# Causal attention on pairs of heads, one on each half of the partitions

## The chip, the cores and the metric

The kernel runs on one core of a Trainium2 chip. The core has five engines with queues of their own: PE (TensorE, matrix products into PSUM; its weight loads are listed as PEld), DVE (VectorE), ACT (ScalarE), POOL (GpSimd) and SP (SyncE, which here issues the DMAs). They meet through semaphores alone. The metric is the device time of one execution in microseconds. A profiled execution gives the start and the duration of each instruction, and the clock that the throttle granted to PE (1.00 is the 2.4 GHz level, 0.50 the 1.2 GHz level).

## The reference

Two transformer layers over one sequence of S = 2048 tokens and D = 128 features, each with an attention and a feed-forward part, both modulated. The change touches the two causal attentions with H = 16 heads of 8 features, the second with a linear bias by distance:

```python
qkv = (xn @ qkv_w + qkv_b).reshape(b, s, 3, H, HD)              # HD = 8
scores = jnp.einsum('bhqd,bhkd->bhqk', q, k) / np.sqrt(HD)
scores = jnp.where(causal[None, None], -jnp.inf, scores)
attn_w = jax.nn.softmax(scores, axis=-1)
attn = jnp.einsum('bhqk,bhkd->bhqd', attn_w, v)
attn = attn.reshape(b, s, d) @ out_w + out_b
```

The rest (a fixed-point recurrence, a gelu layer, an attention over experts with 128-token heads, two expert layers, layer norms) stays as it is.

## The kernel before

Activations are kept transposed, features on the 128 partitions and tokens along the free dimension. An attention is three blocks with barriers between them: `qkv`, `attention`, `attention_out`.

`qkv` splits each q and k value into three bf16 parts (h, m, l) and stores them as 48 rows per head in DRAM, so that one bf16 matmul over 48 rows has nearly fp32 accuracy. ACT copies v to `v_all` (L529).

`attention` treats one head at a time. A head's q and k are loaded to partitions 0 to 47 of `qb` and `kb`, 16 rows of constants follow (positions, and in the rows from `MROW` the negated row maximum of each query as two bf16 parts), and partitions 64 to 127 are zeroed once on POOL (L234, L236). There are three buffers, so loads run two heads ahead. A head has two passes:

- Maxima. For each of 16 query tiles, *pieces* of up to 512 keys (40 per head): PE multiplies into one of three banks `p1` (L316), adds the causal mask on a diagonal piece by a second matmul with the identity (L317), and DVE takes the maximum along the row (L262). When 12 tiles are done ("a") and again for the last 4 ("b"), DVE negates the maximum (L276), POOL splits it in two bf16 parts, PE turns it into rows (L324), DVE copies these out of PSUM (L271), and SP moves them by DMA into the rows of `qb` (L184).
- Scores, transposed. For each block of 512 queries and each two key tiles (a *group*, 20 per head) PE writes two matmuls to two banks of `s2` (L333), with masks (L334); the maximum is subtracted inside the product through the constant rows. ACT takes the exponential of up to 1024 columns at once (L291). For each two groups, four fp32 matmuls, one per key tile and each on its own strip of 32 output partitions, add `v` times probabilities into `acc` (L349). A ninth row of ones in `vb` gives the sums. At the end of a query block ACT copies `acc` out (L294), and SP stores it at the end of the head.

The maxima of the next head are spread between the scores of this one: `items_after` gives the number of pieces that PE issues behind each group and each value step. Heads 0 to 14 run in loops of three (`Fori`) on every engine. The order on each queue is fixed; an engine whose next instruction is not ready waits.

`attention_out` brings the four strips of all heads back as [128, S] (13 heads of them already during the last heads), adds the strips on DVE and POOL (L586, L601, L604), inverts the sums, sends these through DRAM to 16 partitions, spreads them over the heads' partitions on PE (L631), multiplies (L610), projects (L636), adds the bias on ACT (L622) and the residual on DVE (L614), in four rounds of 512 columns.

Of the kernel before, what the change touches and what calls it, by code (L numbers as in the profile page):

```python
# [12 lines left out]
F32 = mybir.dt.float32  # L13
# [30 lines left out]
QB = 512  # L44
NT = S//P

# [3 lines left out]
MROW = 52  # L50
NEG = -3.0e38


def pieces():

    return [(i, k, min(QB, P*(i+1)-k)) for i in range(NT) for k in range(0, P*(i+1), QB)]
PIECES = pieces()
N_PIECE = len(PIECES)
A_TILES = 12
A_LAST = sum(1 for i, _, _ in PIECES if i < A_TILES)  # L60

def slot_items(first):

    out = []
    for n in range(N_PIECE):
        if n == 6 and not first: out.append(("turn_b", None))
        if n == A_LAST+6: out.append(("turn_a", None))
        out.append(("piece", n))
    return out
N_ITEM = N_PIECE+2  # L70
P1_BANKS = 3
ITEM_PRICE = 64
LAG = -0.04

def item_count(n, k):

    return k if isinstance(n, int) and n == 0 else n*N_ITEM-1+k

def item_bank(first, k): return (k if first else k+N_ITEM-1)%P1_BANKS

def groups():

    out = []
    for c in range(S//QB):
        for j in range(0, 4*c+4, 2):
            out.append((c, [(t, max(0, P*(t-4*c))) for t in (j, j+1)]))
    return out
GROUPS = groups(); N_GROUP = len(GROUPS)
N_PAIR = N_GROUP//2
PAIRS_DONE = [sum(c+1 for c in range(b+1)) for b in range(4)]  # L90

def group_cols(g):

    (_, ts) = GROUPS[g]
    w = [QB-f for _, f in ts]
    return [0, w[0]], w, sum(w)

EARLY = H-3


def load_parts(sp, o_dram, strips, sums, h0, h1, signal):


    rows = slice(HD*h0, HD*h1)
    for g in range(4):
        signal(sp.dma_start(sums[rows, g, :], o_dram[h0:h1, g, HD, :].rearrange("h (e s) -> h e s", e=8)), None)
    for g in range(4):
        signal(sp.dma_start(strips[rows, g, :], o_dram[h0:h1, g, 0:HD, :]), g)


def items_after():


    steps = []
    for s in range(2, N_GROUP+2):
        steps.append(((s, "scores"), group_cols(s%N_GROUP)[2]))
        if s%2: steps.append(((s, "pv"), 4*QB))
    works = [ITEM_PRICE+(PIECES[x][2] if kind == "piece" else P) for kind, x in slot_items(False)]
    counts, done, taken, mine, theirs = {}, 0, 0, 0, 0
    for at, work in steps:  # L120
        mine += work/sum(w for _, w in steps)
        while taken < len(works) and theirs < mine-LAG:
            theirs += works[taken]/sum(works)
            taken += 1
        counts[at], done = taken-done, taken
    counts[steps[-1][0]] += len(works)-taken
    return counts

ITEMS_AFTER = items_after()


def attention(nc, tag, c, q_rows, k_rows, q_const, k_const, v_all, ident, mask_q, mask_k, o_dram, strips, sums):
# [5 lines left out]
    with ExitStack() as ctx:  # L138
        sb = lambda n, s, d: ctx.enter_context(nc.sbuf_tensor(tag+n, s, d))
        sem = c.semaphores.of(tag)  # L140
        ps = lambda n, s, d: ctx.enter_context(nc.psum_tensor(tag+n, s, d))
        qb = sb("qb", [P, 3, S], BF16); kb = sb("kb", [P, 3, S], BF16)
        vb = sb("vb", [P, 3, NT, 32], F32)
        probs = sb("probs", [P, 4, 2*QB], F32)
        o_sb = sb("o_sb", [P, 3, S], F32)
        pmax = sb("pmax", [P, NT, 4], F32)
        negmax = sb("negmax", [P, NT], F32)
        zeros = sb("zeros", [P, QB], BF16)
        nothing = sb("nothing", [P, A_TILES], F32)
        split_a = sb("split_a", [P, 2, A_TILES], BF16); split_b = sb("split_b", [P, 2, NT-A_TILES], BF16)  # L150
        turned_a = sb("turned_a", [2*A_TILES, P], BF16); turned_b = sb("turned_b", [2*(NT-A_TILES), P], BF16)
        p1 = ps("p1", [P, P1_BANKS, QB], F32)
        s2 = ps("s2", [P, 2, 2*QB], F32)
        acc = ps("acc", [P, QB], F32)
        s_load = [sem(f"heads_loaded{i}") for i in range(3)]
        s_zero = sem("buffers_zeroed"); s_pmax = sem("pmax_set"); s_item = sem("p1_filled"); s_free = sem("p1_read")
        s_nm = sem("negmax_ready"); s_split = sem("negmax_split")
        s_ma = sem("max_rows_a"); s_mb = sem("max_rows_b")
        s_scores = sem("scores_ready"); s_exp = sem("probs_ready"); s_pv = sem("pv_done"); s_evac = sem("out_copied")
        s_out = sem("out_stored"); s_v = sem("v_ready"); s_early = sem("first_heads_back")  # L160
        block = ctx.enter_context(nc.Block())
        A = A_TILES; B = NT-A_TILES

        BIAS = 2
        def turned(n, part):

            if part == "b": return item_count_next(n, 6 if not (isinstance(n, int) and n == H-1) else 0)+1
            first = isinstance(n, int) and n == 0
            return item_count(n, [k for k, _ in slot_items(first)].index("turn_a"))+1
        def item_count_next(n, k): return (n+1)*N_ITEM-1+k  # L170
        def last_pair(n): return BIAS+(n+1)*N_PAIR

        @block.sync
        def _(sp):
# [30 lines left out]
            with sp.Fori(1, (H-1)//3) as it:  # L205
                for j in range(3): slot(it*3+j, j)
# [1522 lines left out]
```

## Time and profile before

| | |
|---|---|
| median of three runs | 2414.3 us (2374.29 to 2422.13) |
| span of the profiled execution | 2408.5 us |
| mean granted clock of PE | 0.906 |
| busy share of the span | PE 87%, DVE 59%, ACT 44%, POOL 6% |
| attention, block start to last output column, layers 0 and 1 | 534.1 and 534.4 us |

The span runs from the first to the last instruction; for the profiled execution the span is the only time that is given. Matmuls are pipelined, and the listed duration of one is from its start to its last result, so the time that a matmul occupies PE is read from the distance of starts. A DMA row on SP is the time to issue it, not to move the data.

### The profile page before, as it was taken

What the parts mean: (1) busy time and instruction counts of PE and PEld (TensorE: products, weight loads), DVE (VectorE), ACT (ScalarE), POOL (GpSimd) and SP (SyncE); (2) the same over time, 40 slices, a digit from 0 to 9 for tenths busy, and PEclk for the clock granted to TensorE, in tenths of its full rate; (3) what the DMA queues carried; (4) which work ended last, traced back from release to release, by engine and by line L of the source; (5) the groups of instructions that cost most, each with busy time, mean ns of one, the idle gap of its engine ahead of it and who ended that gap; (6) DMA issues with size and microseconds to landing.
All of it is one profiled execution on the core that took longest, in us unless ns stands there. A gap on an engine that the chain in (4) does not pass through costs nothing. (4 is left out here: it accounts for less than half of the span.)

```text
span 2408.5 us, 34150 instructions
## 1 busy us (share of the span) xinstructions
PE 2102.1 (87%) x10606; PEld 1028.7 (43%) x10716; DVE 1418.1 (59%) x2936; ACT 1063.9 (44%) x1657; POOL 134.3 (6%) x230
## 2 busy tenths in 40 slices
PE   6499999994887699799999888499999994689998
PEld 4133333331323423577775333133333331366665
DVE  3577777782592444655566634577778771344443
ACT  2166666663333323244432133166666663233332
POOL 0300000000000000000000000300000000011110
PEclk9799999997697756999999998699999997699999
DMA  2401111122001002100000000401111131111110
GB/s 75 126 20 28 29 31 33 31 53 59 0 0 30 12 0 71 53 1 1 1 1 1 1 0 1 131 15 33 30 34 28 28 70 42 33 61 52 40 61 18
DMA packets 41811, 80.19 MB, mean 33 GB/s; under 512 B 9888, under 2 KB 28376, under 8 KB 38104
## 3 DMA queue, kind: packets, MB, share of 16 engines
q1 hardware_dynamic: 41728, 79.14, 12.4%
q8 instruction: 45, 0.74, 0.1%
q14 instruction: 38, 0.31, 0.0%
HBM read 51.26 MB, written 27.59 MB: 33 GB/s over the span
## 5 line engine op out<-in xcount | busy, mean ns | idle before, releaser
L262 DVE TENSOR_REDUCE att_pmax<-att_p 128x1 f32<-128x512 f32 (+3 forms) x1280 | 702.1, 604 | 203.6 <-PE att_p L317 109.5
L291 ACT ACTIVATE att_probs<-att_s 128x1024 f32<-128x1024 f32 (+2 forms) x640 | 543.2, 894 | 341.8 <-PE att_s L334 197.6
L316 PE MATMUL att_p<-att_kb,att_qb 128*128 128x512 bf16 (+3 forms) x1188 | 382.3, 356 | 73.7 <-POOL att_zeros L242 57.6
L333 PE MATMUL att_s<-att_qb,att_kb 128*128 128x512 bf16 (+3 forms) x1262 | 350.9, 348 | 16.5 <-DMA att_qb<-att_turned_a 8.9
L349 PE MATMUL att_acc<-att_probs,att_vb 128*32 128x512 f32 (+3 forms) x2560 | 340.1, 542 | 0.2
L316 PEld LDWEIGHTS att_p<-att_kb,att_qb 128*128 128x128 bf16 x1280 | 113.0, 98 | 389.7 <-DVE att_pmax L262 281.0
L1418 DVE TENSOR_TENSOR exp_hidden<-exp_silu,exp_b_ps 128x512 f32<-128x512 f32 x128 | 88.0, 687 | 159.3 <-PE exp_b_ps L1331 157.0
L1133 ACT ACTIVATE moa_probs<-moa_s_ps,moa_negmax 128x512 f32<-128x512 f32 x128 | 87.8, 697 | 200.8 <-DVE moa_negmax L1103 200.8
L333 PEld LDWEIGHTS att_s<-att_qb,att_kb 128*128 128x128 bf16 x1280 | 117.7, 98 | 129.5 <-ACT att_probs L291 40.6
L1382 ACT ACTIVATE exp_silu<-exp_a_ps 128x512 f32<-128x512 f32 x128 | 76.5, 598 | 175.8 <-PE exp_a_ps L1331 175.8
L1074 PE MATMUL moa_acc<-moa_turned,values 128*128 128x128 f32 x1024 | 142.2, 282 | 4.8 <-DVE moa_turned L1093 3.0
L1052 PE MATMUL moa_s_ps<-keys,queries 128*128 128x512 f32 (+3 forms) x352 | 126.1, 482 | 14.2 <-PEq L945 12.4
L1074 PEld LDWEIGHTS moa_acc<-moa_turned,values 128*128 128x128 f32 x1024 | 124.0, 191 | 31.2 <-DVE moa_turned L1093 25.4
L1344 PE MATMUL exp_o_ps<-exp_hidden,exp_wo_sb 128*128 128x512 f32 x256 | 113.7, 592 | 0.0
L317 PE MATMUL att_p<-consts_bf 128*128 128x128 bf16 x512 | 112.6, 223 | 0.4 <-DVE att_pmax L262 0.4
L334 PE MATMUL att_s<-consts_bf 128*128 128x128 bf16 x512 | 98.8, 221 | 0.9 <-issue 0.9
L294 ACT ACTIVATE att_o_sb<-att_acc 128x512 f32<-128x512 f32 x128 | 76.4, 597 | 23.8 <-PE att_acc L349 23.8
L349 PEld LDWEIGHTS att_acc<-att_probs,att_vb 128*32 128x32 f32 x2560 | 50.6, 108 | 84.3 <-issue 61.1
L1101 DVE TENSOR_REDUCE moa_pmax<-moa_s_ps 128x1 f32<-128x512 f32 x128 | 82.1, 682 | 3.8 <-PE moa_s_ps L1056 3.0
L465 ACT ACTIVATE ln_squares<-ln_centred 128x512 f32<-128x512 f32 x36 | 22.5, 626 | 139.1 <-DVE ln_centred L441 139.1
L1109 DVE TENSOR_REDUCE moa_total<-moa_sums 128x1 f32<-128x4 f32 x32 | 5.0, 157 | 121.4 <-ACT moa_probs L1133 121.4
L1052 PEld LDWEIGHTS moa_s_ps<-keys,queries 128*128 128x128 f32 x352 | 57.0, 193 | 39.0 <-issue 28.2
(229 smaller groups left out, 2695.6 us busy)
## 6 DMA issues: line engine op xcount, KB each, us to landing
o_parts<-att_o_sb SPq DMA_DIRECT2D x128, 72.0 KB
exp_gates<-gate_rows SPq DMA_DIRECT2D x8, 1024.0 KB, 5.8
strips<-o_parts SPq DMA_DIRECT2D x8, 832.0 KB
att_kb<-k_rows SPq DMA_DIRECT2D x32, 192.0 KB, 2.9
att_qb<-q_rows SPq DMA_DIRECT2D x32, 192.0 KB, 3.3
band<-near_band SPq DMA_DIRECT2D x8, 512.0 KB, 4.2
exp_w_sb<-in_L_ffn_w SPq DMA_DIRECT2D x16, 256.0 KB, 2.8
q_rows<-qkv_part_h SPq DMA_DIRECT2D x6, 512.0 KB, 4.7
```

The lines of the kernel that those rows point to most:

```text
L262: dve.tensor_reduce(pmax[:, i, k0//QB:k0//QB+1], p1[:, bank, 0:w], AX.X, ALU.max).then_inc(s_free, 1)
L291: act.activation(probs[:, g%4, 0:w], s2[:, g%2, 0:w], ACT.Exp).then_inc(s_exp, 1)
L316: mm = pe.matmul(p1[:, bank, 0:w], qb[:, u, i*P:(i+1)*P], kb[:, u, k0:k0+w], start=True, stop=True)
L317: if diagonal: mm = pe.matmul(p1[:, bank, w-P:w], ident[:, :], mask_q[:, :], start=False, stop=True, skip_group_check=True)
L333: mm = pe.matmul(s2[:, g%2, a:a+n], kb[:, u, t*P:(t+1)*P], qb[:, u, c*QB+f:(c+1)*QB], start=True, stop=True)
L334: if diagonal: mm = pe.matmul(s2[:, g%2, a:a+P], ident[:, :], mask_k[:, :], start=False, stop=True, skip_group_check=True)
L349: mm = pe.matmul(acc[strip:strip+32, f:QB], vb[:, u, t, :], probs[:, g%4, at[j]:at[j]+w[j]], start=st, stop=last, skip_group_check=True)
L1052: mm = pe.matmul(s_ps[:, k, a - k0:z - k0], q, keys[:, which, a:z], start=(a == k0), stop=True, skip_group_check=True)
L1074: mm = pe.matmul(acc[:, i % 2, 0:P], values[:, 4 * k + j, :], turned[:, k, j * P:(j + 1) * P], start=(k == 0 and j == 0), stop=(k == C - 1 ...
L1133: act.activation(probs[:, i % 2, k * QB:(k + 1) * QB], s_ps[:, k, :], ACT.Exp, bias=negmax[:, i % 2:i % 2 + 1], accum_out=sums[:, i % 2, k ...
L1344: mm = pe.matmul(o_ps[:, b, :], wo_sb[:, u, f, :], hidden[:, b % 2 * F + f, :], start=False, stop=True, skip_group_check=True)
L1418: dve.tensor_tensor(hidden[:, b % 2 * F + f, :], silu[:, k % 4, :], b_ps[:, k % 2, :], ALU.mult).then_inc(s_hidden, 1)
```

## The change

Two heads, 2n and 2n+1, are treated as a pair. Head 2n lies on partitions 0 to 63 of `qb` and `kb` and head 2n+1 on 64 to 127 (`HALF`), so a matmul of maxima or scores uses 64 rows of PE. Masks, whose identity has 128 rows, become two matmuls of 64 rows each. The maxima are negated, split, turned and moved for each pair and block of 512 queries (a *chunk*, 32 in all) for both heads at once. A *unit* of scores is one key tile for both heads, on two banks, and one exponential; a value step takes two units, with the four strips of `acc` as two heads times even and odd key tiles, 9 rows each. `qkv` writes v straight to `vb`, for all heads, so POOL no longer copies v; nothing is zeroed but a small tile. All loops are unrolled, and `order_of_work` writes down one order for PE, one for ACT and one for SP's transfers, by a plan with a time for each step: of what can start within 150 ns of the earliest, it prefers turns, then pieces, then scores, then value steps. Pairs 1 to 7 take the query blocks in the order 3, 2, 1, 0. The projection moves into the same block: strips of a chunk are stored after each chunk, brought back when the last pair's chunk is done, sums are added and turned on PE, inverted on DVE, spread on POOL, widened on PE, then multiplied, projected and added as before.

```diff
+CHUNKS = [(n, c) for n in range(N_PAIR) for c in chunk_order(n)]
+PIECES = [(n, c, i, k0, min(QB, P*(i+1)-k0), h) for n, c in CHUNKS for i in range(4*c, 4*c+4)
+          for k0 in range(0, P*(i+1), QB) for h in range(2)]
+UNITS = [(n, c, t) for n, c in CHUNKS for t in range(4*c+4)]
...
+def order_of_work():
+    HOP, NEAR_ENOUGH, LANDING = 200, 150, 4000
+    moves = [(0.0, "load", n) for n in range(3)]
...
+        soonest = min(offers)[0]
+        start, _, kind = min((o for o in offers if o[0] <= soonest+NEAR_ENOUGH), key=lambda o: o[1])
...
+            rows[turn] = vector+2600
+            moves.append((vector, "rows", turn))
...
+            if e in PAIR_ENDS and PAIR_ENDS[e]+3 < N_PAIR: moves.append((pe, "load", PAIR_ENDS[e]+3))
...
+            def load(n):
+                u = n%3
+                if n >= 3: sp.wait_ge(s_scores, LAST_UNIT[CHUNKS[4*(n-3)+3]]+1)
+                for h in range(2):
+                    for dst_rows, rows, const in ((kb, k_rows, k_const), (qb, q_rows, q_const)):
+                        sp.dma_start(dst_rows[HALF*h:HALF*h+NROW, u, :], rows[2*n+h, :, :]).then_inc(s_load[u], 16)
+                        sp.dma_start(dst_rows[HALF*h+NROW:HALF*h+HALF, u, :], const(2*n+h)).then_inc(s_load[u], 16)
+            def max_rows(k):
+                n, b = CHUNKS[k]
+                if k >= 2: sp.wait_ge(s_rows[k%2], 32*(k//2))
+                sp.wait_ge(s_free, RING_NO["turn", k]+1)
+                for h in range(2):
+                    sp.dma_start(qb[HALF*h+MROW:HALF*h+MROW+2, n%3, b*QB:(b+1)*QB], turned[8*h:8*h+8, k%2, :]).then_inc(s_rows[k%2], 16)
...
+            for kind, x in MOVE_ORDER:
+                if kind == "load": load(x)
+                elif kind == "rows": max_rows(x)
+                elif kind == "store": store(x)
+                else: bring_back(x)
...
+                pool.tensor_copy(spread[:, :, :, :], inverse[:, :].rearrange("p (k h) -> p k h", k=4).unsqueeze(3).to_broadcast([P, 4, H, HD])).then_inc(s_spread, 1)
+                pool.tensor_tensor(strips[:, 0, cols], strips[:, 0, cols], strips[:, 1, cols], ALU.add).then_inc(s_both, 1)
...
+                    if k >= 2 and FIRST_PIECE[n, b] == x: dve.wait_ge(s_nm, k-1)
+                    dve.tensor_reduce(pmax[:, k%2, h, i-4*b, k0//QB:k0//QB+1], p1[:, bank, 0:w], AX.X, ALU.max).then_inc(s_free, 1)
...
+                    act.wait_ge(s_scores, x+1)
+                    if x >= N_PROBS: act.wait_ge(s_pv, (x-N_PROBS)//2+1)
+                    act.activation(probs[:, x%N_PROBS, :, 0:w], s2[:, x%2, :, 0:w], ACT.Exp).then_inc(s_exp, 1)
...
+            def piece(x, at):
+                n, b, i, k0, w, h = PIECES[x]
+                bank, u = at%P1_BANKS, n%3
+                if x%PIECES_A_PAIR == 0: pe.wait_ge(s_load[u], 128*(n//3+1))
+                room(at)
+                mm = pe.matmul(p1[:, bank, 0:w], qb[head(h), u, i*P:(i+1)*P], kb[head(h), u, k0:k0+w], start=True, stop=True)
+                if k0+w == P*(i+1):
+                    for part in range(2):
+                        mm = pe.matmul(p1[:, bank, w-P:w], c.ident_halves[head(h), part, :], c.mask_q[head(h), part, :], start=False, stop=True, skip_group_check=True)
+                mm.then_inc(s_item, 1)
...
+            def scores(e):
...
+                if t == 0: pe.wait_ge(s_rows[k%2], 32*(k//2+1))
+                if e >= 2: pe.wait_ge(s_exp, e-1)
+                for h in range(2):
+                    mm = pe.matmul(s2[:, e%2, h, 0:w], kb[head(h), u, t*P:(t+1)*P], qb[head(h), u, b*QB+f:(b+1)*QB], start=True, stop=True)
+                if t >= 4*b:
+                    for part in range(2):
+                        for h in range(2):
+                            mm = pe.matmul(s2[:, e%2, h, 0:P], c.ident_halves[head(h), part, :], c.mask_k[head(h), part, :], start=False, stop=True, skip_group_check=True)
...
+                for e in (2*p, 2*p+1):
+                    t = UNITS[e][2]
+                    f, w = unit_cols(e)
+                    for h in range(2):
+                        strip = 64*h+32*(t%2)
+                        mm = pe.matmul(acc[strip:strip+HD+1, f:QB], vb[:, 2*n+h, t, :], probs[:, e%N_PROBS, h, 0:w],
+                                       start=(t == 0 or (t == 1 and b > 0)), stop=(t >= 4*b+2), skip_group_check=True)
...
+            for j in range(1, NB):
+                if j > 1: add_sums(j)
+                widen(j)
+                project(j)
...
-                    act.activation(v_all[:, 4 * v:4 * v + 4, :], v_ps[:, v % 2, :].rearrange("p (t d) -> p t d", t=4),
-                                   ACT.Copy).then_inc(s_vcopy, 1)
+                    for k in range(4):
+                        copy = act.activation(vb[:, :, 4 * v + k, 0:HD], v_ps[:, v % 2, k * D:(k + 1) * D].rearrange("p (h e) -> p h e", h=H), ACT.Copy)
+                    copy.then_inc(s_vcopy, 1)
```

## Rows read from the trace of the kernel before

**Rows 1.** The page: span, busy shares, ACT's exponentials, a DMA with its median landing time.

```profile
span 2408.5 us, 34150 instructions
...
PE 2102.1 (87%) x10606; PEld 1028.7 (43%) x10716; DVE 1418.1 (59%) x2936; ACT 1063.9 (44%) x1657; POOL 134.3 (6%) x230
...
L291 ACT ACTIVATE att_probs<-att_s 128x1024 f32<-128x1024 f32 (+2 forms) x640 | 543.2, 894 | 341.8 <-PE att_s L334 197.6
...
att_qb<-q_rows SPq DMA_DIRECT2D x32, 192.0 KB, 3.3
```

**Rows 2.** Busy us by stretch: PE, PEld, DVE, ACT, POOL, granted clock, DMA share, GB/s.

```profile
87.37:100.39 13.02, 0.00 (x0) 0.00 (x0) 0.11 (x1) 1.28 (x1) 12.67 (x7) 0.50 0.38 81
100.39:578.00 477.61, 459.26 (x3065) 171.33 (x3120) 360.87 (x704) 306.70 (x384) 17.64 (x80) 0.98 0.16 33
209.90:238.47 28.57, 28.09 (x193) 10.74 (x196) 22.66 (x45) 19.19 (x24) 1.11 (x5) 1.00 0.15 29
578.00:621.42 43.42, 16.13 (x18) 4.84 (x18) 13.29 (x15) 2.75 (x4) 4.49 (x1) 0.54 0.12 33
1526.39:2060.78 534.39, 477.19 (x3083) 176.79 (x3138) 374.40 (x720) 310.75 (x389) 34.80 (x87) 0.93 0.16 34
...
1100.00:1140.00 40.00, 39.36 (x249) 30.60 (x250) 24.15 (x58) 15.78 (x44) 0.00 (x0) 1.00 0.00 1
```

**Rows 3.** PE in order of time: start us, us, line, operation, count.

```profile
212.94 0.22 PE L334 MATMUL att_s<-consts_bf 128*128 128x128 bf16 x1
213.00 0.22 PE L333 MATMUL att_s<-att_qb,att_kb 128*128 128x128 bf16 x1
213.05 0.22 PE L334 MATMUL att_s<-consts_bf 128*128 128x128 bf16 x1
...
215.35 0.59 PE L333 MATMUL att_s<-att_qb,att_kb 128*128 128x512 bf16 x2
215.78 0.38 PE L316 MATMUL att_p<-att_kb,att_qb 128*128 128x512 bf16 x1
216.09 1.05 PE L349 MATMUL att_acc<-att_probs,att_vb 128*32 128x512 f32 x8
217.07 0.45 PE L316 MATMUL att_p<-att_kb,att_qb 128*128 128x512 bf16 x2
```

**Rows 4.** Groups of one head, 209.90 to 238.47, by shape: busy us, mean ns.

```profile
L349 PE MATMUL att_acc<-att_probs,att_vb 128*32 128x512 f32 x56 | 10.6, 604 | 0.0
```

**Rows 5.** DVE in order of time, head 0's maxima.

```profile
100.90 12.26 DVE L262 TENSOR_REDUCE att_pmax<-att_p 128x1 f32<-128x128 f32 x24 [13.33 <-PE att_p L317]
```

**Rows 6.** POOL in order of time, start of the block, the first of two alike.

```profile
87.54 5.21 POOL L234 MEMSET att_qb<- 64x6144 bf16 x1
```

**Rows 7.** SP's issues in order of time: last of eight load issues, and a maxima-rows pair.

```profile
90.56 0.42 SPq L178 DMA_DIRECT2D att_qb<-in_q_const  x1
...
126.57 1.26 SPq L184 DMA_DIRECT2D att_qb<-att_turned_b  x2
```

**Rows 8.** All engines in order of time, `attention_out` of layer 0.

```profile
600.45 4.49 POOL L586 TENSOR_TENSOR strips<-strips 128x2048 f32<-128x2048 f32 x1 [44.36 <-DMA strips<-o_parts]
...
612.12 2.08 PE L636 MATMUL out_out_ps<-strips,w_out 128*128 128x512 f32 x2
...
616.24 0.69 DVE L610 TENSOR_TENSOR strips<-strips,out_bcast_ps 128x512 f32<-128x512 f32 x1 [0.53 <-PE out_bcast_ps L631]
...
620.67 0.75 DVE L614 SCALAR_TENSOR_TENSOR h<-attended,consts,h 128x512 f32<-128x512 f32 x1 [0.96 <-ACT attended L622]
```

**Rows 9.** ACT in order of time, `qkv` of layer 0.

```profile
60.12 0.58 ACT L529 ACTIVATE v_all<-qkv_v_ps 128x512 f32<-128x512 f32 x1
61.37 0.63 ACT L532 ACTIVATE qkv_part_m<-qkv_rest 128x512 bf16<-128x512 f32 x1 [0.67 <-DVE qkv_rest L517]
```

**Rows 10.** Groups of the whole span: busy us, mean ns.

```profile
L1317 POOL TENSOR_TENSOR exp_gated<-h,exp_gates 128x512 f32<-128x512 f32 x32 | 41.7, 1306 | 230.2 <-DVE exp_gated_low L1402 204.0 <-DMA exp_wo_sb<-in_L_ffn_wo 26.2
L1140 ACT ACTIVATE queries<-moa_acc 128x128 f32<-128x128 f32 x32 | 8.9, 277 | 1.2 <-PE moa_acc L1074 1.2
```

More of the change, by code:

```diff
@@ L50 @@
 MROW = 52
+HALF = 64
 NEG = -3.0e38
[L54 to L70, printed above, removed]
@@ L71 @@
-P1_BANKS = 3
[L72 to L127, printed above, removed]
@@ L129, with chunk_order @@
-ITEMS_AFTER = items_after()
-def attention(nc, tag, c, q_rows, k_rows, q_const, k_const, v_all, ident, mask_q, mask_k, o_dram, strips, sums):
+P1_BANKS = 3
+N_PROBS = 6
+def chunk_order(n):
+    return [0, 1, 2, 3] if n == 0 else [3, 2, 1, 0]
+CHUNKS = [(n, c) for n in range(N_PAIR) for c in chunk_order(n)]
+CHUNK_NO = {x: k for k, x in enumerate(CHUNKS)}
+PIECES = [(n, c, i, k0, min(QB, P*(i+1)-k0), h) for n, c in CHUNKS for i in range(4*c, 4*c+4)
+          for k0 in range(0, P*(i+1), QB) for h in range(2)]
@@ new lines, in bring_back @@
+            def bring_back(b):
+                k = CHUNK_NO[N_PAIR-1, b]
+                cols = slice(b*QB, (b+1)*QB)
+                for parity in range(2): sp.wait_ge(s_out[parity], 16*copies(k, parity))
+                for half in range(2):
+                    parts = o_dram.rearrange("n (h r) s -> (n h) r s", h=2)[:, 32*half:32*half+HD+1, cols]
+                    sp.dma_start(strips[:, half, cols], parts[:, 0:HD, :]).then_inc(s_back[b], 16)
+                    sp.dma_start(sums[:, half, cols], parts[:, HD, :]).then_inc(s_back[b], 16)
@@ L307, in _ @@
+            for j in range(1, NB): project(j)
         @block.tensor
         def _(pe):
[L309 to L320 removed]
@@ L352, in body @@
-            def body(m, u, more=True):
-                un = (u+1)%3
-                coming = iter(enumerate(slot_items(False)) if more else ())
-                def items(count):
-                    for _, (k, (kind, x)) in zip(range(count), coming): item(m+1, un, k, kind, x, False)
-                for s in range(2, N_GROUP+2):
-                    if s < N_GROUP: scores(m, u, s)
-                    elif more: scores(m+1, un, s-N_GROUP)
-                    items(ITEMS_AFTER[s, "scores"])
-                    if s%2:
-                        pv(m, u, (s-3)//2)
-                        items(ITEMS_AFTER[s, "pv"])
-                    if s == 2 and not more: last_turn()
@@ new lines, in add_sums, with widen @@
+            def add_sums(j):
+                b = FINAL[j]
+                pe.wait_ge(s_back[b], 64)
+                if j: pe.wait_ge(s_inv, j)
+                for k in range(4):
+                    for half in range(2):
+                        mm = pe.matmul(p1[:, 0, k*H:(k+1)*H], sums[:, half, b*QB+k*P:b*QB+(k+1)*P], c.ident[0:H, 0:H],
+                                       start=(half == 0), stop=(half == 1), skip_group_check=True)
+                mm.then_inc(s_total, 1)
+            def widen(j):
+                pe.wait_ge(s_spread, j+1)
+                if j: pe.wait_ge(s_norm, j)
+                for k in range(4):
+                    mm = pe.matmul(p1[:, 1, k*P:(k+1)*P], spread[:, k, :, :].rearrange("p h e -> p (h e)"), c.ident[:, :], start=True, stop=True)
+                mm.then_inc(s_wide, 1)
```

489 lines of the change are left out of this document (210 added, 279 removed).

## The prediction

> **What bounds the kernel now.** I read the page's engine shares first, then the busy table by stretch, then one head instruction by instruction. Over the whole span PE is busy 87%, DVE 59% and ACT 44% [rows 1]; that is an average over many stages, so the stretches decide. The two attention stages, from the start of their block to the last output column, take 534.1 us (87.37 to 621.42, the sum of three windows) and 534.4 us [rows 2], 44% of the span. In the steady state a head takes 28.57 us, in which PE is busy 28.09, DVE 22.66 and ACT 19.19, at granted clock 1.00, the 2.4 GHz level [rows 2]. PE is the bound: it idles half a microsecond per head, and ACT's idle time ahead of its exponentials, 341.8 us over both stages, is a wait for PE's scores [rows 1].
>
> The head can be rebuilt from PE's start times. Two 512-column bf16 matmuls start 0.43 us apart (215.35 to 215.78), so one costs 0.215; a 128-column one costs 0.055 (212.94, 213.00, 213.05) [rows 3]. A probability-times-value step of eight records (four 512-column fp32 matmuls in two passes, one on each 32-column strip) occupies 216.00, where the bf16 one ahead of it ends (215.78+0.215), to 217.07: 1.07 to 1.09 us [rows 3]. The eight passes take 1.05 us together and 0.60 each [rows 3, 4], so four strips run at once. Per head: maxima 24 x 0.215 + 16 diagonal x (0.134 + 0.055 for the mask) = 8.2; scores the same 8.2; ten value steps 10.9; zeroing and two turns 0.6. That is 27.9 of 28.57; 0.65 is weight loads and gaps.
>
> **The change part by part.** (a) *Matmuls on 64 rows.* A head's q and k fill 64 partitions, and head pairs sit on the two halves, in different banks. Whether two halves run together no row of before shows. Bounds: as the four strips do (one price for both) [rows 3], or one after the other (two prices). I take together, since the nearest row has a divided array at work at once. In their own sentences: the Trainium skill, page "TensorE: Matmul & The Clock Gate", Part 3, has a table in which four row tiles gave 3.07x, not 4x. By that an overlapped stretch would cost an estimated 1.3 times as much; no run here shows it yet.
>
> Scores of a pair: 24 full units 5.2, 16 diagonal 2.1, and the masks, whose number doubles (each in two halves of 64 rows): 64 x 0.055, overlapped 1.8 or not 3.5, I take 2.6; together 9.9. Maxima: 48 full pieces are 10.3 in series. The written order puts the second head's piece directly behind the first's in 150 of 320 cases (counted in the order that the new code writes), which saves 0.47 x 5.15 = 2.4. The 32 diagonal pieces (4.3) and their 64 masks (3.5) I take in series, because a head's masks stand between its piece and the partner's: 15.7. Ends: 13.0 with every full piece overlapped, 18.1 with none.
>
> (b) *Value steps.* Four strips are now two heads times two tiles: 20 steps per pair as before, but four of them carry only 256 and 128 columns: 16 x 1.09 + 4 x 0.67 (0.43 of streaming and the same 0.24 around it) = 20.1. Turns with their change of form 1.2, zeroing 0.4, gaps twice 0.65 = 1.3. PE per pair: 15.7+9.9+20.1+2.9 = **48.6**; 45.1 at best, 59.2 with no overlap. Now it is 57.1 for two heads.
>
> (c) *DVE.* Head 0 of before runs on DVE's pace alone: 24 pieces, 9984 columns, in 12.26 us [rows 5]. 34816 columns and 80 pieces of a pair are between 40.9 (by pieces) and 42.8 (by columns); four maxima and four copies at 0.2 each, and some semaphore hops, make **44**. So DVE comes within 10% of PE and is the floor of this change. ACT: exponentials 543.2/32 heads = 17.0 [rows 1], 34 per pair, and four evacuations instead of eight at 0.6: 36.4, covered. I take 48.5 per pair.
>
> (d) *Around the loop.* PE's first 11 us in a block run on DVE's pace and leave PE half idle: +5. So pieces to last column: 8 x 48.5 + 5 = 393, against 477.6 [rows 2]: **-84.6**. The drain, 12 steps behind the last piece, is inside PE's 388.
>
> (e) *Start of the block.* 13.0 us pass before the first piece, on POOL's zeroing (two at 5.21) [rows 2, 6]. Of it 0.7 stays; then eight load issues, 3.7 us (87.37 to 91.0), and 3.3 to land [rows 1, 7] set the start: 7. **-6.0**.
>
> (f) *Projection inside.* After the last evacuation 43.4 us pass now [rows 2]: store, new block, sums, a trip through DRAM, an add of 4.49 on POOL, four rounds of about 4 [rows 8]. After: the first chunk goes through under cover of the loop. For the others a round is sums, reciprocal, spread on POOL, widening on PE, product, projection, each step waiting for the last. With PE at a granted 0.54, nearly always the 1.2 GHz level [rows 2], 512 fp32 columns take 2.1 us, DVE's product 0.69 and its last step 0.75, ACT's copy between them like the product [rows 8], POOL's 512 columns 1.3 [rows 10], the small steps some 0.5 each: 4.5 for the second chunk, 7.5 for the third and fourth, 1.5 at the end = 21. Meanwhile the last chunk is stored and fetched; its fetch is behind another fetch on SP, some 12 us, which adds about 1: 22. **-21.4**; between -29 (rounds of 5) and -13 (of 10).
>
> (g) *Projections of q, k, v.* One ACT copy of 0.58 [rows 9] becomes four strided ones of a quarter each; ACT's 128-column copies elsewhere take 0.28 [rows 10], four of them 1.1. It lies where ACT waits 0.67 for DVE [rows 9]: at most +0.5 for each of four, half hidden: **+1**. If the cover were gone, +2.
>
> (h) *SP's queue.* At a pair's end the load of the pair three ahead (eight issues, 3.7 us) stands in front of the next pair's first maxima rows, which take about 1.3 more to issue [rows 7]. In the written order PE has two value steps and some seven pieces in that gap, 3.6 to 5 us, so 0 to 3.5 us at five boundaries; the chunks behind have 13 or more pieces as cover. DVE works on from the ring meanwhile for three banks, 1.8 us. I count 1 us a boundary, inside 48.5's rounding and the (d) sum, and price the rest below. Straight code takes the place of loops; the stage at 1100 to 1140 us is straight too, and PE is busy 39.36 of 40 there at 12 matmuls and weight loads per us [rows 2]. The pair needs some 18 per us, which no row shows: nothing if fetch keeps up, else in the first rival.
>
> Sum for a layer: -84.6 - 6.0 - 21.4 + 1 = -111; two layers -222. The profiled execution is known by its span of 2408.5 [rows 1]; 2186.5 is the span after. The median of the runs shown, 2414.3, lies 5.8 above that span: **2192**.
>
> **The rivals.** *PE and DVE in lock-step.* Two engines with 48 and 44 us of work share three banks and a fixed order; each stall of one (SP's rows late, a unit late by one ACT hop, instruction supply) is a stall of the other. For it: before, with 28.1 against 22.7, there was slack of 6 us per head, now 4 us per pair. Against: the order gives pieces half a pair of lead over the scores. Price: 53 per pair, +36 a layer, 2264. In a sentence of its own: the skill's 3.07x of 4 would, on some 10 us of overlapped work a pair, cost 3 us a pair, 2240, which falls in this case.
>
> *No overlap.* The change then doesn't do what it is for: 59.2 per pair is slower than now (57.1), and only (e) and (f) are left, with the smaller value steps: 8 x 10.7 = 86 of the 111 are lost: 2363. Against it: the strips [rows 3].
>
> *Slower.* No overlap, and each change from one half of the rows to the other is charged like a change of form: the surplus of a value step, 1.09 - 0.853 of streaming, is 0.24 for two changes, 0.12 each. The order has 174 changes of half per pair: 21 us, 80 per pair, 8 x 31.5 - 111 = +141 a layer, 2696. It turns to a loss from 0.02 us a change on. Against it: 512- and 128-column matmuls with new weights follow each other here at 0.215 and 0.055 with nothing lost [rows 3], but none of them changes rows.
>
> **How the numbers follow.** Forecast 0.64 (2120 to 2235, pairs of 44.5 to 51), lock-step 0.21, no overlap 0.10, slower 0.05. A range of 2120 to 2310 holds the forecast and nearly all of lock-step; its low end is DVE's floor (44 to 44.5 per pair: -64 on 2192, and a few us of (f)). 2% is about what a measurement of this kernel tells from no change (its three runs lie 2% apart). Faster by more: the first two cases and a third of the no-overlap case, 0.88; within 2%: 0.07; slower: 0.05.
>
> **What would show it.** Right: score records of two halves that start together, so that a full unit with both heads takes 0.22 us of PE and not 0.43; a pair in 45 to 51 us with DVE busy over 85%; the first piece 7 us after the first load's issue; some 22 us from the last evacuation to the end. Wrong: halves one after the other; PE idle on the rows' DMA for more than 2 us at pair boundaries; DVE idle over 15% in the middle; or a granted clock well below 1.00 in the loop, which I assumed to stay as it is.

## The result, and the profile after

The changed kernel takes 2271.72 us (median of 4 runs, 2244.67 to 2297.23) against 2394.3 (2374.04 to 2422.13). The ratio is 0.9465, 95% interval 0.9437 to 0.9492: 5.35% faster, where 2192 us was predicted. The profiled execution takes 2248.31 us, its span is 2246.5.

One thing has to be known to read these times: of the stages between the two attentions, which the change doesn't touch, one or another runs at the 1.2 GHz level in some executions and at 2.4 in others, so that 864 to 921 us pass there (905.0 in the profiled execution of before, 875.4 after), and the ratio above compares the faster executions of both kernels, not the medians. So the attention's own stage, from the first load's issue to the last column out, is what is compared below: 534.05 us before, 464.4 after in layer 0, 534.39 and 469.2 in layer 1. The forecast for a stage was 423.

The page of the changed kernel: span, shares, ACT's exponentials, and PE's scores with their idle time ahead (answers to [rows 1]).

```profile
span 2246.5 us, 32170 instructions
...
PE 1960.8 (87%) x11916; PEld 992.8 (44%) x11918; DVE 1397.3 (62%) x2930; ACT 1016.3 (45%) x1617; POOL 107.5 (5%) x206
...
L297 ACT ACTIVATE att_probs<-att_s 128x1024 f32<-128x1024 f32 (+3 forms) x640 | 539.5, 898 | 313.5 <-PE att_s L332 214.3
...
L332 PE MATMUL att_s<-att_qb,att_kb 64*128 64x512 bf16 (+3 forms) x1280 | 290.7, 374 | 35.0 <-DMA att_qb<-att_turned 31.6
```

The busy table by stretch, with the columns of [rows 2]: start to first piece, first piece to last evacuation, one pair, from the last maxima to the last evacuation, the projection, and the whole of layer 1.

```profile
86.77:94.37 7.60, 0.00 (x1) 0.11 (x2) 0.00 (x0) 1.28 (x1) 1.18 (x3) 0.50 0.88 181
94.37:527.48 433.11, 402.02 (x3682) 146.51 (x3683) 358.36 (x709) 282.51 (x353) 16.55 (x68) 0.92 0.14 39
249.60:301.60 52.00, 49.13 (x458) 17.51 (x455) 44.55 (x89) 35.25 (x46) 1.61 (x8) 0.93 0.15 42
504.07:527.48 23.41, 22.50 (x229) 10.38 (x228) 3.09 (x7) 17.59 (x24) 4.08 (x6) 1.00 0.23 74
527.48:551.19 23.71, 15.32 (x58) 10.42 (x56) 5.43 (x8) 2.07 (x4) 3.66 (x4) 0.63 0.20 62
1426.58:1895.79 469.21, 419.90 (x3738) 158.59 (x3739) 363.82 (x717) 285.97 (x357) 21.40 (x75) 0.89 0.15 42
```

The start (7.6 us, 7 forecast) and the projection (23.7, 22 forecast) came as expected. The loop between them took 433.1 us instead of 393: there lies what is missing. The pair in the third row takes 52.0, PE is busy 94% of it and DVE 86%, and the granted clock is 0.93, not 1.00. Over the whole loop it is 0.92, where it was 0.98 before [rows 2]: by these shares an estimated 69 of the 433.1 us pass at 0.50 (0.08 x 433.1 / 0.5), against 19 of 477.6 before.

PE in order of time, pieces and scores of two heads (answers to [rows 3]).

```profile
303.81 0.39 PE L316 MATMUL att_p<-att_kb,att_qb 64*128 64x512 bf16 x2
304.04 0.38 PE L332 MATMUL att_s<-att_qb,att_kb 64*128 64x512 bf16 x2
304.25 0.38 PE L316 MATMUL att_p<-att_kb,att_qb 64*128 64x512 bf16 x1
304.25 0.59 PE L332 MATMUL att_s<-att_qb,att_kb 64*128 64x512 bf16 x2
```

Each of the first two rows is two matmuls of 512 columns, one on each half; the next pair starts 0.23 and 0.21 us later, where one matmul alone took 0.215 before. The halves work at once, at the price of one, and not only in two matmuls of a kind: at 304.25 a piece and a score start together. (The Trainium skill, page "TensorE: Matmul & The Clock Gate", Part 3, has 3.07 times for four row tiles; with two tiles this trace shows the full factor.)

All engines around a pair boundary, here the one from pair 1 to pair 2 (SPq is SP's issue of DMAs).

```profile
220.74 0.32 SPq L208 DMA_DIRECT2D att_kb<-k_rows  x1
...
224.10 0.42 SPq L209 DMA_DIRECT2D att_qb<-in_q_const  x1
224.57 0.42 SPq L219 DMA_DIRECT2D o_parts<-att_o_sb  x1
225.10 1.28 SPq L215 DMA_DIRECT2D att_qb<-att_turned  x2
229.07 1.03 PE L332 MATMUL att_s<-att_qb,att_kb 64*128 64x512 bf16 x3 [3.72 <-DMA att_qb<-att_turned]
229.73 1.02 ACT L297 ACTIVATE att_probs<-att_s 128x1024 f32<-128x1024 f32 x1 [8.16 <-PE att_s L332]
```

SP issues the eight loads, then a store, and only then the next pair's first maxima rows, at 225.10, although DVE had turned them out of PSUM by 222.75. PE has run through its other work and idles 3.72 us for them. The busy table around that stall:

```profile
225.00:228.00 3.00, 0.35 (x3) 0.16 (x3) 1.43 (x3) 0.00 (x0) 0.00 (x0) 0.72 0.97 206
228.00:230.80 2.80, 1.73 (x10) 0.74 (x10) 0.62 (x2) 1.07 (x2) 0.00 (x0) 0.50 0.00 0
230.80:234.20 3.40, 3.40 (x24) 1.06 (x24) 2.76 (x5) 3.19 (x4) 0.00 (x0) 0.66 0.20 77
234.20:237.60 3.40, 3.39 (x33) 1.03 (x32) 3.21 (x6) 2.48 (x3) 0.00 (x0) 1.00 0.00 0
```

After three almost idle microseconds the granted clock is at 0.50, the 1.2 GHz level, and it is back at 1.00 by 234.2: the stall is paid a second time, in matmuls at half speed. Over both layers the scores' idle time for the rows is 31.6 us (the page's row above).

### The profile page after: what moved, and what is told of

Its sections match the earlier page's. It is cut to its first block and busy times, and to the rows that moved or that the text cites. A ratio compares the mean times of both kernels' runs of the same rounds, so it can differ in the third digit from the quotient of the medians.

```text
span 2246.5 us, 32170 instructions
## 1 busy us (share of the span) xinstructions
PE 1960.8 (87%) x11916; PEld 992.8 (44%) x11918; DVE 1397.3 (62%) x2930; ACT 1016.3 (45%) x1617; POOL 107.5 (5%) x206
## 5 line engine op out<-in xcount | busy, mean ns | idle before, releaser
L297 ACT ACTIVATE att_probs<-att_s 128x1024 f32<-128x1024 f32 (+3 forms) x640 | 539.5, 898 | 313.5 <-PE att_s L332 214.3
L316 PE MATMUL att_p<-att_kb,att_qb 64*128 64x512 bf16 (+3 forms) x1280 | 362.2, 380 | 70.7 <-DMA att_qb<-in_q_const 47.5
L332 PE MATMUL att_s<-att_qb,att_kb 64*128 64x512 bf16 (+3 forms) x1280 | 290.7, 374 | 35.0 <-DMA att_qb<-att_turned 31.6
L351 PE MATMUL att_acc<-att_probs,vb 128*9 128x512 f32 (+3 forms) x2560 | 312.1, 541 | 0.0
L316 PEld LDWEIGHTS att_p<-att_kb,att_qb 64*128 64x128 bf16 x1280 | 100.7, 95 | 367.7 <-DVE att_pmax L263 314.2
L319 PE MATMUL att_p<-consts_bf 64*128 64x128 bf16 x1024 | 132.1, 230 | 0.0
L332 PEld LDWEIGHTS att_s<-att_qb,att_kb 64*128 64x128 bf16 x1280 | 86.7, 96 | 75.3 <-DMA att_qb<-att_turned 34.5
L319 PEld LDWEIGHTS att_p<-consts_bf 64*128 64x128 bf16 x1024 | 87.9, 101 | 26.6 <-issue 7.7
L336 PE MATMUL att_s<-consts_bf 64*128 64x128 bf16 x1024 | 95.8, 219 | 0.0
L336 PEld LDWEIGHTS att_s<-consts_bf 64*128 64x128 bf16 x1024 | 68.9, 95 | 20.0 <-issue 0.9
```

What stands on the lines that cost most here:

```text
L297: act.activation(probs[:, x%N_PROBS, :, 0:w], s2[:, x%2, :, 0:w], ACT.Exp).then_inc(s_exp, 1)
L316: mm = pe.matmul(p1[:, bank, 0:w], qb[head(h), u, i*P:(i+1)*P], kb[head(h), u, k0:k0+w], start=True, stop=True)
L319: mm = pe.matmul(p1[:, bank, w-P:w], c.ident_halves[head(h), part, :], c.mask_q[head(h), part, :], start=False, stop=True, skip_group_chec ...
L332: mm = pe.matmul(s2[:, e%2, h, 0:w], kb[head(h), u, t*P:(t+1)*P], qb[head(h), u, b*QB+f:(b+1)*QB], start=True, stop=True)
L336: mm = pe.matmul(s2[:, e%2, h, 0:P], c.ident_halves[head(h), part, :], c.mask_k[head(h), part, :], start=False, stop=True, skip_group_chec ...
L351: mm = pe.matmul(acc[strip:strip+HD+1, f:QB], vb[:, 2*n+h, t, :], probs[:, e%N_PROBS, h, 0:w], start=(t == 0 or (t == 1 and b > 0)), stop= ...
```

## The experiments

Stage is layer 0's time from the first load's issue to the last column; a pair runs from the evacuation of its first chunk (ACT's copy of `acc`) to that of the next pair's. Behind them stand the untouched time between the two attentions and the whole of the same profiled execution. "Plan" names the times that the planner of the order reckons with.

| kernel | stage | pairs 1 to 6 | between | us |
|---|---|---|---|---|
| changed kernel | 464.4 | 51.1 52.0 50.3 52.0 46.6 51.1 | 875.4 | 2248.3 |
| load behind the rows | 446.7 | 46.6 49.9 46.6 50.9 47.6 51.1 | 920.3 | 2256.2 |
| half of the maxima | 451.2 | 50.5 50.8 51.1 51.0 44.9 46.5 | 868.2 | 2210.2 |
| load behind, half of the maxima | 425.9 | 44.8 47.6 44.8 47.4 44.9 46.5 | 920.5 | 2208.4 |
| two banks | 572.6 | 66.8 64.4 65.4 64.0 61.9 62.9 | 876.3 | 2462.2 |
| load behind, plan: rows 4000 | 457.9 | 49.2 51.0 51.0 50.0 49.2 51.0 | 871.5 | 2225.0 |
| load behind, plan: true DVE | 444.4 | 47.4 in all | 919.5 | 2238.5 |
| load behind, plan: both | 444.2 | 47.7 in all | 864.4 | 2187.9 |
| plan: both, load in front | 467.8 | 53.4 54.0 52.9 53.6 47.7 47.7 | 906.7 | 2279.8 |
| load behind, plan: both, half of the maxima | 416.0 | 44.9 in all | 869.1 | 2139.8 |
| load behind, plan: both, idle work | 443.6 | 47.7 in all | 916.9 | 2243.9 |

### The load in SP's queue

```diff
-            if e in PAIR_ENDS and PAIR_ENDS[e]+3 < N_PAIR: moves.append((pe, "load", PAIR_ENDS[e]+3))
+            if e in PAIR_ENDS and PAIR_ENDS[e]+3 < N_PAIR: moves.append((pe+8000, "load", PAIR_ENDS[e]+3))
```

> The load of the pair three ahead is issued some 8 us later, behind the maxima rows of the next pair's first chunk; nothing else changes. Theory A (at five pair boundaries of a layer SP issues eight load DMAs ahead of the rows, PE stands still for about 3 us there and then runs 6.8 us at granted clock 0.5): each of these boundaries gives back 4 to 5 us, 40 to 50 us for both layers, about 2200 us. Rival B (PE and DVE in lock-step over three banks; the wait for the rows only shows up where DVE would hold PE anyway, as at the boundary from pair 6 to pair 7, which has no load and yet takes 51.1 us from store to store): at most 10 us less, 2235 or more.

The whole time, 2257.7 us (median of 4, 2251.68 to 2262.29), looks like theory B. But all of it that was lost again lies between the attentions: 920.3 us there against 875.4. The stages took 446.7 and 451.3 us, 17.7 and 17.9 less: 35.6 for both, between the two theories. All engines at the same boundary:

```profile
216.36 1.27 SPq L215 DMA_DIRECT2D att_qb<-att_turned  x2
...
219.15 1.94 ACT L297 ACTIVATE att_probs<-att_s 128x1024 f32<-128x1024 f32 x2 [4.05 <-PE att_s L332]
...
221.97 0.43 SPq L208 DMA_DIRECT2D att_kb<-k_rows  x1
```

ACT waits 4.05 us instead of 8.16. The edit gave back 7.3 us up to pair 1's first evacuation (111.7 to 104.4 from the stage's start), and 4.5, 2.1, 3.7 and 1.1 in pairs 1 to 4. Of the six pairs, three now take 46.6 to 47.6, the others still 49.9 to 51.1, as the last one did before the edit too, without any load at its boundary. So a second cause holds there. The busy table of a longer pair and of a shorter one in this run:

```profile
238.60:288.50 49.90, 48.04 (x458) 17.63 (x455) 44.57 (x89) 35.25 (x46) 1.62 (x8) 0.97 0.16 44
192.00:238.60 46.60, 45.77 (x455) 16.70 (x454) 44.15 (x89) 35.11 (x45) 1.62 (x8) 1.00 0.17 47
```

DVE's time is nearly the same in both. The longer one has 1.9 us of idle PE instead of 0.8, and a granted clock of 0.97 instead of 1.00.

### Which engine sets the pace

```diff
-                    dve.tensor_reduce(pmax[:, k%2, h, i-4*b, k0//QB:k0//QB+1], p1[:, bank, 0:w], AX.X, ALU.max).then_inc(s_free, 1)
+                    dve.tensor_reduce(pmax[:, k%2, h, i-4*b, k0//QB:k0//QB+1], p1[:, bank, 0:w:2], AX.X, ALU.max).then_inc(s_free, 1)
```

> DVE takes the maximum of every second column of a piece (the maxima of the other columns are left out), so a piece costs it about half; PE's work is unchanged. Theory A (DVE sets the pace only while pair 0 starts up): first piece to last evacuation of a layer falls by 10 to 20 us, the steady pair by 1 us or less from its 51.3. Rival B (DVE's pace is felt in every pair through the ring of banks): the steady pair falls to 47 us or under, 35 us or more a layer.

Each theory was right in its place. The four pairs with a load at their boundary stay at 50.5 to 51.1; the two without one fall from 46.6 and 51.1 to 44.9 and 46.5. First piece to last evacuation fell by 14.6 us (433.1 to 418.5).

```diff
-P1_BANKS = 3
+P1_BANKS = 2
+PLAN_BANKS = 3
...
-        room = freed[len(freed)-P1_BANKS] if len(freed) >= P1_BANKS else 0
+        room = freed[len(freed)-PLAN_BANKS] if len(freed) >= PLAN_BANKS else 0
...
```

> The ring of maxima uses two banks instead of three, with the order of all engines unchanged. Theory A (the ring has slack but at the boundaries): a pair gets 1 to 3 us longer, 20 to 50 us for both layers. Rival B (PE and DVE are in lock-step and three banks only just hold): 5 us a pair or more, over 80 us for both layers.

Theory B, by far: a pair takes 61.9 to 66.8 us, the stage 108 us more. The busy table of one pair with two banks: PE is busy 82% and DVE 71%, neither is the bound; they wait for each other.

```profile
288.80:353.20 64.40, 52.77 (x452) 17.03 (x451) 46.02 (x88) 36.24 (x45) 1.62 (x8) 0.92 0.13 34
```

The two single edits together:

> Both single changes at once: the load behind the rows, and DVE reducing every second column (the maxima of the others are left out). Alone they took 17.7 and 13.2 us off layer 0's stage (464.4 to 446.7 and 451.2). Theory C (one boundary holds two waits, one behind the other: SP's load ahead of the rows, and a stretch of the written order in which PE issues pieces at DVE's pace; taking one away leaves the other and the fall of the granted clock): together more than the sum, all pairs at 45 to 47 us, the stage at 405 to 420 us, both layers some 95 us under the changed kernel. Rival (two separate costs): their sum, the stage at about 433 us. Theory B's end (lock-step is a property of two equally loaded engines, and the order has no weak place): with DVE at half load the load's place no longer matters, the stage stays at 446 to 451.

38.5 us off the stage, against 30.9 for the sum of the two: more than the sum, less than theory C asked for (405 to 420). The boundary holds two waits that partly cover each other, but pairs of 47.6 and 47.4 are left between those of 44.8.

### The plan behind the order

The planner's own prices were next. It reckons 115 ns + 1.042 a column for a piece on DVE, 47.1 us a pair with turns; in the trace pieces of 512 columns start 0.60 us apart and those of 128 columns 0.21 (listed with 0.28), and DVE is busy for 44.6 us of a pair. And it reckons 2600 ns from DVE's copy to the rows in place, where the boundary above shows 1.28 of issue and 2.7 of landing.

```diff
-            vector = max(vector, pe+HOP)+115+1.042*w
+            vector = max(vector, pe+HOP)+156+0.875*w
...
-            rows[turn] = vector+2600
+            rows[turn] = vector+4000
```

The rows' time alone (with the load behind), then both, then DVE's price alone:

> The load behind the rows, and the planner reckons 4000 ns from DVE's copy of the turned maxima to the rows in place instead of 2600 (the trace has 1.3 us of issue and 2.7 of landing); the order on PE and ACT is written anew by it. Theory C: scores no longer stand ahead of rows that aren't there, the alternation of 46.6 and 50 us pairs that was left goes to a steady 47 to 49, layer 0's stage to 436 to 442 us. Rival B: within 3 us of 446.7.

> As the plan with 4000 ns for the rows, and a piece costs DVE 156 ns + 0.875 ns a column in the plan (the traces' durations: 0.27 us for 128 columns, 0.604 for 512) instead of 115 + 1.042. The plan then has 44.6 us of DVE work a pair, not 47.1, so that PE asks for pieces no slower than DVE takes them. Theory C (the loss lies in the order): pairs of 46 to 47.5 us, layer 0's stage at 420 to 430 us, 70 to 85 us less than the changed kernel over both layers. Rival B (two engines of 45 us each in lock-step cannot do better): within 5 us of 446.7 for the stage.

> The load behind the rows and the true price of a piece on DVE in the plan (156 + 0.875 a column), but 2600 ns for the rows as in the changed kernel. So far layer 0's stage took 446.7 us with neither, 457.9 with the 4000 ns alone and 444.2 with both. Theory F (what costs is a plan that believes DVE slower than it is: it reserves 47.1 us a pair and hands PE its pieces too late): steady pairs of 47 to 48 us and the stage at 441 to 447. Rival (it needs the true time of the rows as well, or scores stand ahead of rows that are not there): pairs of 49 to 51 and the stage at 447 to 458.

The first was a miss: 457.9, 11 us worse. Told that rows come later, the plan puts more pieces ahead of the next scores (127 instead of 122 ahead of pair 1's). That this is the cause isn't shown: the order with both prices has 126 there, and its pairs are shorter. With both, all pairs take 47.7, but the stage, 444.2, is only 2.5 under the kernel with the load alone: by the numbers set down, rival B. (In layer 1 it took 441.9 against 451.3.) DVE's price alone gives 47.4 and 444.4, as theory F said; with it the rows' time no longer matters. The whole time of the version with both is 2191.66 us (median of 4; 2187.86 to 2237.25), ratio to before 0.9247 (0.9206 to 0.9288): the best version that computes everything, though by its stages the one with DVE's price alone, run once, is its equal.

The same pair of that version and, with the order unchanged, of the one with half of the maxima; the second row of each is the start, up to pair 1's first evacuation.

```profile
241.80:289.50 47.70, 46.27 (x455) 17.03 (x454) 44.42 (x89) 35.40 (x46) 1.62 (x8) 1.00 0.17 46
86.82:194.10 107.28, 93.79 (x721) 33.01 (x721) 87.40 (x173) 52.68 (x63) 4.03 (x17) 0.80 0.23 50
```

```profile
227.10:272.00 44.90, 44.36 (x455) 16.56 (x454) 27.48 (x90) 35.09 (x45) 1.61 (x8) 1.00 0.18 49
87.54:182.20 94.66, 80.87 (x721) 30.50 (x721) 54.59 (x174) 52.42 (x64) 4.00 (x17) 0.88 0.26 57
```

> The version with the true plan, with DVE reducing every second column (the maxima of the others are left out), order unchanged. Theory B in what is left of it (with the order mended, two engines with 45 us of work each still cost each other 2.7 us in a pair of 47.7): pairs at 45 us, the stage about 20 us shorter (424). Rival (PE and its order alone give 47.7): pairs within 0.7 us of 47.7. In both, if the front is DVE's pace, it loses 10 us or more of its 107 (block start to the first evacuation of pair 1); if it is PE's clock or the rows, under 5.

Theory B: 44.9, with PE busy 99%. So PE alone would need 44.4 us a pair, DVE alone 44.4, and together they take 47.4 to 47.7 even in the best orders that were tried. The start loses 12.6 us, more than the 10 us set down for DVE's pace (its granted clock rose as well, from 0.80 to 0.88; the clock is tried below). (Softmax doesn't depend on the shift, but a maximum over half of the keys bounds no exponent: a probe, not a version.)

The disputed cost by itself, put into the true plan:

```diff
...
+    for n in range(3, N_PAIR):
+        moves.remove(("load", n))
+        moves.insert(moves.index(("rows", 4*(n-2))), ("load", n))
```

> The version with the true plan (stage 444.2 us, pairs of 47.7), with the load of the pair three ahead put back in front of the rows of the next pair's first chunk on SP, and nothing else: the disputed cost by itself. Theory A for the boundary (eight issues of 0.46 us that cannot start before the pair's last scores hold back the rows, PE stands still, and the granted clock falls): 4 to 5 us at each of five boundaries, pairs at 51.5 to 53 up to pair 5 and 47.7 behind, the stage at 464 to 469. Rival (the pieces in between cover it, and what the first run took away was mostly the order's): 1 to 2 us a boundary, the stage under 454.

Theory A: pairs 1 to 4 at 52.9 to 54.0 (the upper end of what was set down, and above), the two without a load unchanged at 47.7, the stage 467.8, 23.6 more. That is 4.7 a boundary on the mean, but 5.2 to 6.3 in pairs 1 to 4 and 1.5 up to pair 1. PE at the boundary of pair 1 to pair 2 (the scores' line is L336 there), and the busy table of pair 2:

```profile
227.07 0.61 PE L336 MATMUL att_s<-att_qb,att_kb 64*128 64x512 bf16 x2 [4.50 <-DMA att_qb<-att_turned]
...
249.00:303.00 54.00, 48.21 (x455) 17.54 (x454) 44.57 (x89) 35.34 (x45) 1.61 (x8) 0.94 0.16 41
```

Against the same pair without the load in front (the row of 241.80), PE idles 5.8 us instead of 1.4 and is busy 1.9 us longer, at a granted clock of 0.94 instead of 1.00: the wait and the slower clock behind it are both paid.

### The start

```diff
-            pe.matmul(acc[:, :], zeros[:, 0:P], zeros[:, :], start=True, stop=True)
+            def filler(): pe.matmul(acc[:, 0:2*P], c.ident_bf[:, :], c.mask_k[:, :, :].rearrange("p a k -> p (a k)"), start=True, stop=True)
+            for _ in range(28): filler()
...
+                    if warm: filler(); filler()
```

> The version with the true plan (stage 444.2 us in layer 0, first piece to last evacuation 410.9, eight pairs at 47.7 are 381.6 of it, so 29 us lie at the front and the end, where the prediction had 5), with idle work added on PE: 28 matmuls of 256 columns with the identity into the accumulator's bank while the first load is on its way, and two behind each of the 26 pieces ahead of the first value step; their results are overwritten. Theory E (the front is long because PE is at granted clock 0.50 for its first 13 us and falls back three times): the clock is at 1.00 by the first piece, and the last evacuation comes 6 to 10 us earlier after the block's start (418.9 before). Rival (the front goes at DVE's pace and at that of the rows, whatever PE's clock): 2 us earlier or less, or later by the filling work.

The busy table with the idle work, then without it:

```profile
95.00:100.00 5.00, 4.76 (x36) 2.26 (x37) 2.88 (x7) 0.00 (x0) 0.00 (x0) 1.00 1.05 202
100.00:104.00 4.00, 4.00 (x26) 1.56 (x24) 3.42 (x9) 0.00 (x0) 0.41 (x2) 1.00 1.02 198
```

```profile
94.80:100.00 5.20, 4.82 (x31) 2.21 (x32) 4.47 (x11) 0.00 (x0) 0.41 (x2) 0.50 1.05 184
100.00:104.00 4.00, 3.45 (x17) 1.42 (x15) 3.59 (x10) 0.00 (x0) 0.00 (x0) 0.50 1.05 179
```

The clock was at 1.00 in the first pieces (it fell back later, to 0.78 and 0.77 between 115 and 130 us), and the last evacuation came 420.0 us after the start, 1.1 later than without. The 6 to 10 us of theory E aren't there. But the idle work stood in the way itself: in the first 5 us DVE was busy 2.88 with it and 4.47 of 5.20 without. So a faster clock that is bought with work behind each piece gains nothing; that the clock costs the start nothing isn't shown. DVE is busy 87.40 of the start's 107.28 us in the true plan, and 8 of them lie ahead of the first piece, so some 12 us at most could be gained there without less work on DVE.

### The overlap

```diff
-                    mm = pe.matmul(s2[:, e%2, h, 0:w], kb[head(h), u, t*P:(t+1)*P], qb[head(h), u, b*QB+f:(b+1)*QB], start=True, stop=True)
+                    mm = pe.matmul(s2[:, e%2, h, 0:w], kb[head(0), u, t*P:(t+1)*P], qb[head(0), u, b*QB+f:(b+1)*QB], start=True, stop=True)
```

and the same in pieces and masks; in the second kernel `head(e%2)` for a unit and `head(x//2%2)` for a piece stand in the place of `head(0)`.

> The second head's maxima and scores are computed from the first head's rows and operands (its own keys, queries and masks on partitions 64 to 127 are left out), so no two matmuls in a row stand on different halves; counts, sizes and order are those of the changed kernel. If the overlap of halves is what PE's gain is made of, PE loses about 5.2 (full score units) + 2 (diagonal ones) + 1.7 (masks) + 2.4 (pieces) = 11 us a pair, 85 us a layer, +170 us, about 2420. Rival B (DVE's pace and the waits set the pair, PE has slack): some 4 us a pair, +70 us or less.

> Both heads of a unit, or of a piece, are computed from the operands of one head (the other head's own are left out), the first head's for even units and the second head's for odd ones, so both halves are used in turn and seldom at once. With all on the first half the granted clock stayed at 0.50 and a pair took 109 us, which is 54.6 at the 2.4 GHz level. Theory D (the clock fell because one half of the array had nothing to do): the clock is back at 0.9 or more and a pair takes 54 to 58 us, the stage some 490 us. Rival (it falls because the halves do not work at once): the clock stays at 0.50 and a pair at 105 to 109 us.

The first took 3109.77 us, which neither theory had. The busy table of 800 us of its first attention:

```profile
150.00:950.00 800.00, 791.31 (x3296) 263.29 (x3294) 348.30 (x638) 278.80 (x324) 11.63 (x58) 0.50 0.06 17
```

PE is busy 99% and the granted clock stays at 0.50; a pair takes 109 us, by an estimate half of that, 54.6, at the other level. With the halves used in turn:

```profile
265.70:321.60 55.90, 52.95 (x456) 19.56 (x454) 44.64 (x90) 35.13 (x45) 1.60 (x8) 0.91 0.15 39
```

Theory D holds in clock, pairs (54.8 to 55.9 in pairs 1 to 4; 49.0 and 53.3 in the two without a load) and stage (498.3): 2.2 to 4.5 us a pair more than the changed kernel. Overlap is left in it between a unit's scores and a piece on the other half (300.41 and 300.51), so for a pair with none at the 2.4 GHz level there is only the estimate of 54.6. That is some 10 us above the 44.4 that PE needs with the overlap, close to the 11 set down.

## Why the prediction was right, and where its size was off

The direction and the mechanism were right: two heads at once on PE, the start and the projection shortened. The time was 56 us too low by the profiled execution, 80 by the median (in the span 60: +41.4 and +45.8 in the two stages, -26.6 in untouched ones, -0.6 ahead). Part of this is luck: both times lie above the 2120 to 2235 of the forecast's own case and beside the 2264 of the lock-step rival, for which the range had been drawn up to 2310, and the pairs, 50.5 us on the mean, lie between the forecast's 48.5 and the rival's 53.

*(a), (b): PE.* Two halves run together (the rows of 303.81), as taken. The 48.6 was too high: PE's bare need is 44.4, under the 45.1 that was set as its best case, and one reason is that a piece overlaps a score on the other half too (304.25), which the sum left out. *(c): DVE*, 44 forecast, 44.4 measured. *The pair*, 48.5: with the load out of the way the changed order gives 48.8 (292.7/6), so the value taken held, but not for its reason: it is not PE's work but two equal engines (44.4 each) plus 3.3 to 4.4 us of waiting for each other. The lock-step rival had that mechanism; with DVE's work cut from 44.4 to 27.5 us each pair lost 2.8 us.

*(d): around the loop, +5.* This term was mis-sized most. With the load behind the rows, first piece to last evacuation is 415.5 us, and eight pairs are 390.3: 25 us, not 5. What failed is "PE's first 11 us": not they alone but the whole start depends on DVE, which is busy 87.40 of its 107.28 us in the true plan, and it gets 12.6 shorter with DVE's work cut. The drain, 23.4 us in which DVE is done (the row of 504.07 above), is PE's work, as the prediction had it: PE is busy 22.50 of it at a granted clock of 1.00. It may still be paid once more where DVE needs as long as PE, since DVE's lead has to be built up at the start; that is argued, not shown, for with DVE fast 24 us are left all the same (383 less 8 x 44.9 in the probe with the true plan). What these are made of wasn't tried; the clock, at 0.50 until some 20 us after the block's start, is a candidate again there.

*(h): SP's queue, 1 us a boundary.* Mis-sized too, at the top of the 0 to 3.5 that were priced and above: 3.5 on the mean (17.7/5) in the changed order, 4.7 in the better one, and single boundaries from 1.1 to 7.3. The stall itself is 3.7; that the clock falls behind it wasn't in the price, though the prediction named "PE idle on the rows' DMA for more than 2 us" and "a granted clock well below 1.00" as what would show it wrong. Together, 0.3 x 8 + 20 + 17.7 are the 40 us that the loop took more; the split is that of the run with the load behind the rows. The other doubt in (h), whether straight code is fetched fast enough for some 18 instructions per us, is settled: with 909 matmuls and weight loads in 44.90 us (the row of 227.10), 20 per us, PE is busy 99%.

*(e)* 7.6 for 7, right. *(f)* 23.7 for 22, right in sum and not in its parts: the second chunk ended 3.8 us after the last evacuation, the third and fourth took 9.8 to 10.1 each, not 7.5. One round, all engines in order of time:

```profile
537.83 2.07 PE L373 MATMUL att_p<-att_normed,w_out 128*128 128x512 f32 x2 [0.78 <-DVE att_normed L281]
539.83 3.59 PE L360 MATMUL att_p<-consts,att_sums 16*128 16x16 f32 x16
...
543.46 0.56 DVE L277 RECIPROCAL att_inverse<-att_p 128x64 f32<-128x64 f32 x1 [2.05 <-PE att_p L360]
```

The sums, sixteen small fp32 matmuls, take 3.59 us at the low clock and were counted as a "small step" of 0.5. *(g)* ACT's four copies take 0.79 us together, where one took 0.58 [rows 9], and the block begins at 86.8 us against 87.4 before (85.6 to 89.0 in the other runs): no loss to be seen.

*The base.* The sum was made against an execution whose queries stage (one of those between the attentions) was at 0.50 and took 92.4 us against 50.4 after. So the forecast carried some 40 us that have nothing to do with the change; over all untouched stages the difference was 26.6, and that much of the error it hid.

## What to carry to other kernels

Where two engines of nearly equal load share a ring, the work costs neither the one nor the other but some more than either: here 47.4 to 47.7 us a pair for 44.4 each, and a start at the pace of the one that runs ahead. A transfer that can start only when a stage ends must not stand ahead, on its queue, of the one that the next stage starts with. A planner's prices have to come from the trace, for a price that is too high on one engine holds back the other (with DVE's mended, pairs of 46.6 to 51.1 us became 47.4, though layer 0's stage gained 2.3 us only); and where an untouched stage can jump by 45 us, compare the stage and not the run.

## What the runs showed of the hardware

Two matmuls on the two halves of the rows start together, and the next two 0.21 to 0.23 us later, one matmul's time (512 columns, bf16), so nothing is lost by the division. With bf16 products on the first half alone, the value steps on all rows as ever, PE was busy 99% at a granted clock of 0.50 for 800 us; with the same products on the halves in turn the clock was 0.91, and with 128 rows, half of them zero, 0.98 [rows 2]. What in it decides was not taken further. And the queries stage ran wholly at one level or the other in kernels that differ in the attentions alone: its 64 matmuls kept PE busy for 36.0 us in the changed kernel and for 66.2 in the one with the true plan and the load in front.
